# A graph layer's gather laid out in groups of eight tiles instead of four

## What was changed

The group becomes eight tiles, fetched as two half-groups of four into a ring of ten half-group buffers (40 tiles, before 32). The levels of all tiles, `a1t` and the new `m_all`, stay in one table of the whole gather, so that the two copies of a group into `lb` and the product with `same` go; the running scale is now exp(-relu(rise)) with one more small ScalarE operation. The first columns of two buckets are packed into one 32-bit word, so that VectorE loads four words for eight tiles and takes them apart in registers. Masks, members and weights are held by halves, the one-hot masks in three buffers of eight tiles (before eight of four). The accumulator is cleared in the first iteration, after the second group's one-hot, instead of ahead of the loop. Each engine has a new order of steps over 110 iterations. The indirect transfers themselves are the same 880.

The diff, cut to its core (bodies that only change their indices are left out):

```diff
-G = 4
+G, H = 8, 4
 NG = GT // G
-RING = 8
+RING = 10
 TW = C + 2
...
         a1_rows = take(2, P)
-        a1t, same = take(4, GT), take(4, GT)
-        bt_i = take(4, GT, I32)
+        level = take(4, 2 * GT + 1)
+        a1t, m_all = level[:, 0:GT], level[:, GT:2 * GT + 1]
+        bt_i = take(4, GT // 2, I32)
-        lane_all = take(2, GT, I32)
+        rows = take(2, RING * H * TW)
+        rows_in = [rows[:, j * H * TW:(j + 1) * H * TW] for j in range(RING)]
+        alpha = [take(2, G) for _ in range(3)]
         at[5], ends[5] = R3 + (NE - LATE) * 4 * F, R4
-        rows_in = [take(2, G * TW) for _ in range(RING - 2)] + [take(5, G * TW) for _ in range(2)]
-        hot = [take(5, G * P // 2, BF16) for _ in range(RING)]
-        masked = [take(2, G * P) for _ in range(2)]
-        member = [take(2, G * P) for _ in range(2)]
-        weight = [take(2, G * P), take(5, G * P)]
-        alpha = [take(2, G) for _ in range(RING)]
+        hot = [take(5, G * P // 2, BF16) for _ in range(3)]
+        masked = [take(5, H * P) for _ in range(2)]
+        member = [take(5, H * P) for _ in range(2)]
+        weight = [take(5, H * P) for _ in range(2)]
+        lane_all = masked[0][:, 0:GT // 2].bitcast(I32), masked[1][:, 0:GT // 2].bitcast(I32)
...
+                o(v.tensor_scalar(bt_f[0:1, h * HW:(h + 1) * HW], psum[5 + h][0:1, 0:HW], -float(TW), float((NT - 1) * TW),
+                                  ALU.mult, ALU.add))
+            o(v.tensor_copy(shift[:, :], psum[0][:, 0:1]))
+            dve.wait_ge(S("v_tables"), o.n)
+            pairs_of = bt_f.rearrange("o (t k) -> o t k", k=2)
+            o(v.tensor_scalar(bt_i[0:1, :], pairs_of[:, :, 1], 14, None, ALU.logical_shift_left))
+            o(v.memset(m_all[:, 0:1], 0.0))
+            dve.wait_ge(S("v_tables"), o.n)
+            o(v.tensor_tensor(bt_i[0:1, :], bt_i[0:1, :], pairs_of[:, :, 0], ALU.bitwise_or))
+            dve.wait_ge(S("v_tables"), o.n)
...
+            for u in range(2 * NG):
+                j = u % RING
+                if u >= RING:
+                    pool.wait_ge(S("product_done"), (u - RING + 1) * H)
+                for q in range(H):
+                    t = u * H + q
+                    pool.indirect_dma_start(rows_in[j][:, q * TW:(q + 1) * TW], None, table_d[:, :],
+                                            bass.IndirectOffsetOnAxis(ap=col_all[:, t:t + 1], axis=0))\
+                        .then_inc(S(f"rows_in{j}"), 16)
...
+            def turn(g, h):
+                if g >= 1:
+                    pe.wait_ge(S("member_ready"), 2 * (g - 1) + h + 1)
+                    pe.wait_ge(S("max_done"), 2 * (g - 1) + h + 1)
+                for q in range(H):
+                    pe.wait_ge(S("masked_ready"), g * G + h * H + q + 1)
+                    last = nc.tensor.transpose(psum[h][:, q * P:(q + 1) * P], masked[h][:, q * P:(q + 1) * P], ident[:, :])
+                last.then_inc(S("masked_turned"), 1)
+            def product(g, h):
+                for q in range(H):
+                    t = g * G + h * H + q
+                    pe.wait_ge(S("weight_ready"), t + 1)
+                    if t >= H:
+                        pe.wait_ge(S("acc_done"), t - H + 1)
+                    mm(psum[4 + q][:, 0:C + 1], weight[h][:, q * P:(q + 1) * P],
+                       rows_in[(2 * g + h) % RING][:, q * TW:q * TW + C + 1], start=True, stop=True)\
+                        .then_inc(S("product_done"), 1)
+            def levels(g):
+                pe.wait_ge(S("shift_ready"), g + 1)
+                if g >= 2:
+                    pe.wait_ge(S("z_ready"), g - 1)
+                for q in range(G):
+                    t = g * G + q
+                    if q % H == 0:
+                        pe.wait_ge(S("member_ready"), 2 * g + q // H + 1)
+                    last = mm(psum[2 + g % 2][:, 2 * q:2 * q + 2], member[q // H][:, q % H * P:(q % H + 1) * P],
+                              level[:, t:t + GT + 2:GT + 1], start=True, stop=True)
+                last.then_inc(S("edge_done"), 1)
+            for i in range(NG + 1):
+                if i < NG:
+                    turn(i, 0)
+                if i >= 1:
+                    product(i - 1, 0)
+                if i < NG:
+                    turn(i, 1)
+                if i >= 1:
+                    product(i - 1, 1)
+                if i < NG:
+                    levels(i)
...
+            def mask(g, h):
+                if h == 0:
+                    act.wait_ge(S("hot_ready"), g + 1)
+                    act.wait_ge(S("a2s_ready"), g + 1)
+                if g >= 1:
+                    act.wait_ge(S("masked_turned"), 2 * (g - 1) + h + 1)
+                for q in range(H):
+                    r = h * H + q
+                    a(masked[h][:, q * P:(q + 1) * P], hot[g % 3][:, r * P:(r + 1) * P], ACT.Copy,
+                      scale=a2s[g % 2][:, r:r + 1]).then_inc(S("masked_ready"), 1)
+            def weigh(g, h):
+                if h == 0:
+                    act.wait_ge(S("z_ready"), g + 1)
+                    if g >= 2:
+                        act.wait_ge(S("weight_ready"), (g - 1) * G)
+                    a(wexp[g % 2][:, :], zarg[:, :], ACT.Exp).then_inc(S("wexp_ready"), 1)
+                    act.wait_ge(S("wexp_ready"), g + 1)
+                if g >= 1:
+                    act.wait_ge(S("product_done"), (g - 1) * G + (h + 1) * H)
+                for q in range(H):
+                    r = h * H + q
+                    a(weight[h][:, q * P:(q + 1) * P], hot[g % 3][:, r * P:(r + 1) * P], ACT.Copy,
+                      scale=wexp[g % 2][:, r:r + 1]).then_inc(S("weight_ready"), 1)
+            def members(g, h):
+                act.wait_ge(S("max_done"), 2 * g + h + 1)
+                if g >= 1:
+                    act.wait_ge(S("edge_done"), g)
+                a(member[h][:, :], psum[h][:, :], ACT.Sign).then_inc(S("member_ready"), 1)
+            def fade(g):
+                act.wait_ge(S("rise_ready"), g + 1)
+                if g >= 1:
+                    act.wait_ge(S("alpha_ready"), g)
+                a(rel[:, :], rise[:, :], ACT.Relu).then_inc(S("rel_ready"), 1)
+                act.wait_ge(S("rel_ready"), g + 1)
+                if g >= 3:
+                    act.wait_ge(S("acc_done"), (g - 2) * G)
+                a(alpha[g % 3][:, :], rel[:, :], ACT.Exp, scale=-1.0).then_inc(S("alpha_ready"), 1)
+            for i in range(NG + 1):
+                if i < NG:
+                    mask(i, 0)
+                if i >= 1:
+                    weigh(i - 1, 0)
+                if i < NG:
+                    mask(i, 1)
+                if i >= 1:
+                    weigh(i - 1, 1)
+                if i < NG:
+                    members(i, 0)
+                    members(i, 1)
+                    fade(i)
...
+            v.memset(nb_c[1][:, G:G + 1], 0.0).then_inc(S("lanes_ready"), 1)
+            dve.wait_ge(S("lanes_ready"), 3)
+            for h in range(2):
+                v.tensor_copy(lane_row[:, h * GT // 2:(h + 1) * GT // 2], lane_all[h]).then_inc(S("lane_rows"), 1)
+            dve.wait_ge(S("lane_rows"), 2)
+            held = []
+            def pick(g):
+                if g >= 3:
+                    dve.wait_ge(S("weight_ready"), (g - 2) * G)
+                v.tensor_tensor(hot[g % 3].rearrange("p (q r) -> p q r", q=G),
+                                iota_b.unsqueeze(1).to_broadcast([P, G, P]),
+                                lane_row[:, g * G:(g + 1) * G].unsqueeze(2).to_broadcast([P, G, P]), ALU.is_equal)\
+                    .then_inc(S("hot_ready"), 1)
+            def a2_of(g):
+                j = 2 * g % RING
+                return rows[:, j * H * TW:(j + 2) * H * TW].rearrange("p (q c) -> p q c", c=TW)[:, :, C + 1]
+            def offsets(g):
+                for h in range(2):
+                    j = (2 * g + h) % RING
+                    dve.wait_ge(S(f"rows_in{j}"), (2 * g + h) // RING * (16 * H) + 16 * H)
+                if g >= 2:
+                    dve.wait_ge(S("masked_ready"), (g - 1) * G)
+                v.tensor_scalar(a2s[g % 2][:, :], a2_of(g), shift[:, :], 0.5, ALU.add, ALU.max).then_inc(S("a2s_ready"), 1)
+            def edges_of(g):
+                return psum[2 + g % 2][:, 0:2 * G].rearrange("p (q c) -> p q c", c=2)
+            def scores(g):
+                dve.wait_ge(S("edge_done"), g + 1)
+                if g >= 1:
+                    dve.wait_ge(S("wexp_ready"), g)
+                v.tensor_tensor(score[:, :], edges_of(g)[:, :, 0], a2_of(g), ALU.add).then_inc(S("z_steps"), 1)
+            def slopes(g):
+                dve.wait_ge(S("z_steps"), g * 2 + 1)
+                v.scalar_tensor_tensor(leaky[:, :], score[:, :], SLOPE, score[:, :], ALU.mult, ALU.max).then_inc(S("z_steps"), 1)
+            def exponents(g):
+                dve.wait_ge(S("z_steps"), g * 2 + 2)
+                v.tensor_tensor(zarg[:, :], leaky[:, :], edges_of(g)[:, :, 1], ALU.subtract).then_inc(S("z_ready"), 1)
```

(157 more changed lines are left out.)

66 lines of the change are left out of this document (removed).

## The computation

```python
xn = layernorm(x)
h  = xn @ W.T + b
a1, a2 = h @ w_a1.T + b_a1, h @ w_a2.T + b_a2      # one number per node each
v  = leaky_relu(a1[row] + a2[col], 0.01)           # per edge: row is the target, col the source
m  = segment_max(v, row)
ev = exp(v - m[row])
out = segment_sum(ev[:, None] / segment_sum(ev, row)[row] * h[col], row)
x  = x + out + mixer(xn)
x  = x + experts(layernorm(x))                     # 8 experts, the best two of each node
```

## Baseline

| | before |
|---|---|
| median of three runs | 3113.82 us |
| the profiled execution's own time | 3118.44 us |
| its span in the trace | 3116.2 us |
| TensorE busy | 2384.6 us (77%) |
| VectorE busy | 1761.7 us (57%) |
| ScalarE busy | 1228.5 us (39%) |
| GpSimd busy | 1123.5 us (36%) |
| indirect transfers of the gather (line 745) | 880, 860.0 us busy, 977 ns each |
| last of them issued | 1870.1 us into the span |
| last addition of the gather (line 867) ends at | 1906.6 us |

### Profiler output for the unedited kernel

One profiled execution on the slowest core, in us unless ns is written; L12 is line 12 of the kernel. 1 busy time (PEld: TensorE's weight loads), 2 busy tenths in 40 slices (PEclk: granted clock), 3 DMA queues, 4 the chain that ended last, 5 costly groups with the idle time before them and its releaser, 6 DMA issues. The chain is left out here.

```text
span 3116.2 us, 46533 instructions
## 1 busy us (share of the span) xinstructions
PE 2384.6 (77%) x10229; PEld 1628.8 (52%) x10230; DVE 1761.7 (57%) x6232; ACT 1228.5 (39%) x3908; POOL 1123.5 (36%) x1101
## 2 busy tenths in 40 slices
PE   0115888883887978888888887800799999999998
PEld 0113444441655656565656565600477676766775
DVE  7775444443888888888888876730122222222222
ACT  6001222230666666666666652200232333332332
POOL 0000000003777777777777770047111111111111
PEclk9999998995889798989898978855899999999999
DMA  3000111116333333333333355758111112111111
GB/s 149 0 0 19 62 66 61 62 64 210 105 106 106 105 107 105 106 105 105 106 106 105 107 95 123 222 159 284 33 31 30 32 30 32 30 31 31 31 31 25
DMA packets 156691, 258.72 MB, mean 83 GB/s; under 512 B 28097, under 2 KB 109122, under 8 KB 155766
## 3 DMA queue, kind: packets, MB, share of 16 engines
q0 software_dynamic: 62592, 143.11, 19.7%
q1 hardware_dynamic: 93942, 113.93, 11.6%
HBM read 183.18 MB, written 73.75 MB: 82 GB/s over the span
## 5 line engine op out<-in xcount | busy, mean ns | idle before, releaser
L745 POOL DMA_INDIRECT arena<-table,arena x880 | 860.0, 977 | 1007.4 <-DVE arena L826 739.6
L772 PE MATMUL psum<-arena 128*128 128x257 f32 x1760 | 639.6, 469 | 178.3 <-DVE arena L867 154.5
L1262 PE MATMUL psum<-arena 128*128 x1696 | 534.5, 458 | 1.3 <-ACT arena L1337 0.7
L772 PEld LDWEIGHTS psum<-arena 128*128 128x128 f32 x1760 | 317.2, 216 | 410.7 <-issue 293.9
L867 DVE SCALAR_TENSOR_TENSOR arena<-arena,psum 128x257 f32 x880 | 423.2, 481 | 103.5 <-issue 77.4
L1364 DVE TENSOR_TENSOR arena<-psum,arena 128x341 f32<-128x341 f32 x212 | 109.0, 514 | 641.6 <-ACT arena L1319 455.1
L1395 POOL DMA_INDIRECT out<-arena x106 | 164.7, 1553 | 755.5 <-ACT arena L1345 747.8
L1262 PEld LDWEIGHTS psum<-arena 128*128 128x128 f32 x1696 | 305.8, 190 | 162.4 <-issue 38.3
L795 ACT ACTIVATE arena<-arena 128x128 f32<-128x128 bf16 x880 | 281.0, 390 | 219.2 <-DVE arena L881 218.7
L1295 PE MATMUL psum<-arena 128*128 x1272 | 312.8, 388 | 1.1 <-ACT arena L1327 1.1
L808 ACT ACTIVATE arena<-arena 128x128 f32<-128x128 bf16 x880 | 281.1, 390 | 7.1
(11 more groups left out here) (316 smaller groups left out, 3158.4 us busy)
## 6 DMA issues: line engine op xcount, KB each, us to landing
arena<-table,arena POOLq DMA_INDIRECT x880, 2.8
expert_in<-arena SPq DMA_DIRECT2D x1, 13674.0 KB
arena<-expert_in SPq DMA_DIRECT2D x106, 129.0 KB, 2.0
mix_inputs<-arena SPq DMA_DIRECT2D x100, 128.0 KB, 1.8
arena<-mix_inputs SPq DMA_DIRECT2D x50, 256.0 KB, 3.0
arena<-xn SPq DMA_DIRECT2D x98, 128.0 KB, 3.0
arena<-in_w SPq DMA_DIRECT2D x6, 1364.0 KB, 14.9
out<-arena SPq DMA_DIRECT2D x51, 128.0 KB, 2.3
```

The source lines that it names most:

```text
L745: pool.indirect_dma_start(rows_in[j][:, q * TW:(q + 1) * TW], None, table_d[:, :], bass.IndirectOffsetOnAxis(ap=col_all[:, t:t + 1], axis=0))\
L772: mm(psum[4 + q][:, 0:C + 1], weight[b][:, q * P:(q + 1) * P], rows_in[g][:, q * TW:q * TW + C + 1], start=True, stop=True).then_inc(S("pr ...
L1262: last = mm(psum[1 + 2 * h + m][:, 0:FH], xst[b][:, c * P:(c + 1) * P], w13_sb[:, bass.ds(e * (4 * F) + (c * 2 * F + m * F + h * FH), FH)] ...
```

## Timing with the edit

The edit cost 5.0% of the run time.

The changed kernel takes 3273.02 us, median of eight runs (3269.0 to 3274.8), beside 3116.71 us for the kernel before (eight runs): a ratio of 1.0496, 95% interval 1.0483 to 1.0509, some 156 us slower. The gather takes all of it: from its first indirect transfer to its last addition 1163.4 us before, 1321.8 us after (747.78 to 2069.57 us). What follows the gather is 6.6 us shorter.

The account below looks back on a forecast made before the run. The prediction took GpSimd's 880 indirect transfers to bound the gather and the new loop to fit their pace. Sum: 3114 + 2 (tables) - 3 (last addition) = 3113 us, no change, range 3099 to 3138.

Parts of the forecast that it names:

- the bound before: In the gather: GpSimd issues 880 indirect transfers one by one, never waits for a buffer, 1.25 us a tile.
- what the change could give at best: Whole kernel: small operations leave VectorE, which waits anyway, and the ring grows though not full; nothing on the path, no change.
- the new loop fits into ten us per eight tiles, narrowly: Gather loop: chain estimated at 8.5 to 9.2 us, against GpSimd's ten us for eight tiles.
- The sum: New loop's chain from the scores: exponents, additions, picking, column loads, reductions, small steps and level matmuls, 8.5 to 9.2 us.
- the levels at 1 to 1.7 us: Last term of the new loop's chain: TensorE's level matmuls for eight tiles, 1 to 1.7 us.
- VectorE's own steps, 7.5 us in the sum: New loop's chain without level matmuls: exponents 1.4, additions 0.8 and 1.6, picking 1.3, loads 0.4, reductions 1.2, small steps 0.8 us.
- the clock as the way to slower: TensorE in the gather: burstier order, clock 0.88 to 0.70, work needs 530 of 500 us; 3180 us; slower had chance 0.25.
- Ends: Before and after the gather's loop: moved clearing no gain, tables about 2 us more, last addition 3 us less.
- The clearing of the accumulator: Moved behind the second pick: held GpSimd's first transfer over ten us, should hold another just as long; no gain.
- 2 in the prediction: In front of the gather: the tables add about 2 us.
- The 3 us hoped for behind the last transfer: Gather's end: last addition 23 us after the last rows land, guessed about 20 in the new order, 3 us less.

## Afterwards

### Why the prediction was wrong

The prediction said no change, 3113 us in a range of 3099 to 3138; the kernel took 3273.02 us, 5% more.

**Right: the bound before, and what the change could give at best.** It said that GpSimd's 880 transfers at 1.25 us bind the gather, that it never waits for the ring, and that work taken off VectorE therefore gains nothing. VectorE's work fell by 161 us and nothing was gained by it. Where the loop was repaired, GpSimd bound again: with the second half's masks and transposes moved ahead of the weights and products, it issued 393 transfers in 500 us, against 396 before the change, and the kernel took 3112.7 us.

**Wrong: "the new loop fits into ten us per eight tiles, narrowly", 8.5 to 9.2 us.** This is the step that failed; the changed kernel takes 11.70 us. The sum followed the chain from one group's levels to the next along VectorE's steps and, but for the levels themselves, took TensorE's answers to be there when VectorE asked. They were not: VectorE stood still for 2.0 us an iteration for the levels (TensorE's products that turn the running maximum back into a number per edge) and 1.5 us for the second half's transposes. The sum had the levels at 1 to 1.7 us; in the old trace a group of four tiles took 0.95 us at full clock and 1.71 at half, and eight take 1.84 at full clock. VectorE's own steps, 7.5 us in the sum, were priced about right: it is busy 7.1 us an iteration. The sum had nothing for the second transposes, which in TensorE's order stand behind four products of the group before (their masks were ready at 1206.89 us, they ran from 1208.49). Those products in turn wait for the weights, the exponents and the last levels. In the old order the steps of one group were spread over five iterations, and by the code no such loop was closed in one.

**The main cause.** TensorE waits 1.8 us in each iteration for the weights, and its granted clock falls to 0.50 in that wait or soon behind it: from 1 to 2 us after the products begin it was 0.50 in all 43 iterations of the stretch 1000 to 1500 us. Its next two steps, four products (3.57 us in the mean) and the second transposes (0.94 us), both lie on the loop. With products of the identity put into that wait, in the same order, the clock was 0.98, the two steps took 2.00 and 0.60 us, an iteration 10.2 us, and the kernel 3114.6 us: 158 us less with more work. The 1.9 us that the two steps lost at the low clock cover the 1.5 us between 11.7 and 10.2. With the second masks and transposes moved ahead of the weights and products, the clock was 0.89, the products partly still slow, and the kernel took 3112.7 us. So the loss is that slow clock on an in-order loop; taking away either is enough. The Trainium skill, "TensorE: Matmul & The Clock Gate", section "HAM oscillation — how this bites in real kernels", describes a loop that waits in each turn and starts each next turn at half clock. The trace agrees in that the clock falls anew in each turn, but not always by the start: in the first 0.8 us of the products it was 0.50 in 28 of 43 iterations and still 1.00 in five.

**Named, but mispriced: the clock as the way to slower.** The prediction gave it as the strongest rival (a quarter of the chances went to slower): a burstier TensorE whose clock falls to 0.70 and whose total work then exceeds the stretch, 3180 us. The clock fell to 0.79 only, and TensorE stayed busy for just 390 of 500 us. What counted here was less the mean clock than which instructions got the low one: with the additions moved behind the levels' steps and the picks cut in two, the kernel took 3128.5 us at a clock of 0.84 in the stretch. The old kernel had 0.50 at times too, 1203 to 1209 us for one, and still issued 396 transfers in the stretch.

**Ends.** The clearing of the accumulator was to hold another transfer as long as it held the first one, 14.65 us. It held none: the first transfer now takes 1.22 us, and transfers during the clearing 0.95. That gain of 13.4 us, against a start 4.6 us later (2 in the prediction), is in the total and is buried under 110 longer iterations, by an estimate from the stretch (500/342 - 500/396) x 880 = 176 us. The 3 us hoped for behind the last transfer did not come either: the last addition ends 54 us after that transfer is issued, before the change 36.5.

**Checked and set aside.** VectorE now makes the one-hot masks of eight tiles in one operation, the pick, and a transfer of GpSimd that starts during a pick lasts up to 1.9 us instead of 0.95. With each pick cut in two in the changed kernel the mean transfer fell from 1037 to 970 ns and the time stayed, 3279.5 us: GpSimd's waits for a free buffer grew instead.

### What to carry to other kernels

Before merging steps of a software pipeline into fewer, larger ones, write down for each engine the order of its instructions and follow one result round all engines back to its start: everything that stands ahead in an in-order queue is on that loop, whatever its data. Where a trace shows TensorE's clock falling after a wait, price what follows the wait at half clock if it stands on such a loop. Then either fill the wait or move off the loop what runs behind it: here idle products in the wait and the second transposes moved ahead did equally well (3114.6 and 3112.7 us, one run each). A saving on an engine that only waits is worth nothing, and the same edit can gain or not according to which engine binds: cutting the picks in two gained nothing in the changed kernel, and 26 us (3154.6 to 3128.5) in the order with the additions behind the levels' steps, where GpSimd was the bound.

### What the runs showed of the hardware

The pick, an operation of VectorE that compares two bf16 inputs from SBUF, held GpSimd's indirect transfers: each held one ended 0.81 to 0.84 us after the pick's end, in the stretch 1000 to 1500 us of every run (and lasted up to 1.86 us instead of 0.95 in the changed kernel). Which property of the pick does it is not shown. Where the loop keeps the two in phase, in the order with the additions moved behind the levels' steps, 43 of 47 picks of the stretch held one, and the mean transfer rose to 1027 ns. The Trainium skill, "GPSIMD Engine Reference", section "8. Key points", names contention with VectorE's instructions that have two SBUF inputs; the trace of the picks agrees. The clearing, an operation of VectorE that reads nothing, held no transfer in the changed kernel, as these lines of its timeline show:

```profile
763.79 10.81 DVE L991 MEMSET arena<- 128x12900 f32 x1 [2.64 <-issue]
764.81 0.96 POOL L748 DMA_INDIRECT arena<-table,arena  x1 [0.30 <-issue]
766.07 0.95 POOL L748 DMA_INDIRECT arena<-table,arena  x1 [0.30 <-issue]
```

Why the very first transfer of the old kernel lasted 14.65 us, until about the end of the clearing, was not tried and stays open.
